# Criss-cross attention: most row tiles applied among the value products, and most of the next image loaded there

## The diff under test

Row tiles are applied two at a time behind each value tile from the 21st on, in four PSUM banks of their own; 24 of the 32 have been applied with the last value tile, and 8 follow it. The value tiles get three banks instead of four. The four sets of row probabilities are turned behind value tiles 17, 19, 23 and 27. Units 0 to 4 of the next image are loaded behind the stores of value tiles 22 to 30, units 5 and 6 behind the first four column loads. The largest values of units 0, 1 and 2 of the next image are searched among the column tiles, of 3, 4 and 5 among the query products and of 6 and 7 behind them. The softmax steps with the exponential come one pair of value tiles earlier.

```diff
-    EXP_AT = 5
+    EXP_AT = 4
-    BEHIND_V = [("col", 0), ("x", 0), ("col", 1), ("x", 1), ("col", 2), ("x", 2), ("col", 3), ("x", 3), ("x", 4)] + \
-        [("col", n) for n in range(RING, HALF // 2)] + [("x", 5), ("x", 6)]
+    LOAD_AT_TILE = {22: 0, 24: 1, 26: 2, 28: 3, 30: 4}
+    BEHIND_V = [("col", n) for n in range(RING)] + [("x", 5), ("x", 6)] + \
+        [("col", n) for n in range(RING, HALF // 2)]
-    SETS_AT = (24, 28)
+    SET_BEHIND = {17: 0, 19: 1, 23: 2, 27: 3}
+    ROWS_FROM = 20
+    ROWS_BESIDE = 2 * (HALF - ROWS_FROM)
+    ROW_BANKS = 4
-    EARLY_AMAX = 1
+    LARGEST_AT_COLUMN = {8: 0, 16: 1, 24: 2}
+    LARGEST_IN_QK = {1: 3, 3: 4, 5: 5}
+    LARGEST_LATE = (6, 7)
...
-        S_BANK, V_BANK, QK_BANK, PT_BANK = 0, 4, 6, 4
-        V_BANKS = 4
-        OUT_BANKS = (0, 1, 2, 3, 6, 7)
-        OUTS = len(OUT_BANKS)
+        S_BANK, V_BANK, QK_BANK = 0, 4, 6
+        V_BANKS = 3
+        COL_BANKS = (0, 2, 6)
...
+        def out_bank(i):
+            return i % ROW_BANKS if i < COL_FROM else COL_BANKS[(i - COL_FROM) // 2 % 3] + i % 2
...
         def pt_bank(g):
-            return S_BANK + g if g < 2 else PT_BANK + g % 2
+            return 7 if g < SETS else 4 + g % 2
...
             def next_unit(b, m, i):
                 sp.wait_ge(out_mm, b * TILES + ROWS * (i + 1))
+                sp.wait_ge(v_stored[i], b * (ROWS * 64) + ROWS * 64)
                 load(b + 1, 1 - m, i)
...
+                    if following and t in LOAD_AT_TILE:
+                        next_unit(b, m, LOAD_AT_TILE[t])
...
-                v_tiles(b, EARLY, SETS_AT[0])
-                pe.wait_ge(probs, b * 2 + 1)
-                transposes(0)
-                v_tiles(b, *SETS_AT)
-                transposes(1)
-                v_tiles(b, SETS_AT[1], HALF)
-                pe.wait_ge(probs, b * 2 + 2)
-                for g, (kind, n) in enumerate(APPLY):
-                    if 2 <= g + 1 < len(APPLY):
-                        transposes(g + 1)
...
+                for t in range(EARLY, HALF):
+                    v_tiles(b, t, t + 1)
+                    if t in SET_BEHIND:
+                        transposes(SET_BEHIND[t])
+                    if t >= ROWS_FROM:
+                        apply(2 * (t - ROWS_FROM))
+                        apply(2 * (t - ROWS_FROM) + 1)
+                transposes(SETS)
+                for i in range(ROWS_BESIDE, TILES):
+                    if i >= COL_FROM and i % SET == 0 and i // SET + 1 < len(APPLY):
+                        transposes(i // SET + 1)
+                    apply(i)
+                pe.wait_ge(added, b * TILES + TILES - 2)
...
-                    if i < EARLY_AMAX:
-                        amax_of_unit(i)
-
-                for i in range(EARLY_AMAX, UNITS):
-                    amax_of_unit(i)
+                    if i in LARGEST_IN_QK:
+                        largest(b, m, LARGEST_IN_QK[i])
+
+                for i in LARGEST_LATE:
+                    largest(b, m, i)
...
+                        if t >= ROWS_FROM:
+                            add_row(2 * (t - ROWS_FROM))
+                            add_row(2 * (t - ROWS_FROM) + 1)
...
+                    if following and t in LARGEST_AT_COLUMN:
+                        largest(b + 1, 1 - m, LARGEST_AT_COLUMN[t])
...
+            for i in LARGEST_AT_COLUMN.values():
+                largest(0, 0, i)
```

More of the change, by code:

```diff
@@ L208, in criss_cross @@
         v_lo = sem("v_lo")
-        v_stored = sem("v_stored")
+        v_stored = [sem(f"v_stored{i}") for i in range(UNITS)]
         col_loaded = [sem(f"col_loaded{i}") for i in range(RING)]
@@ L286, in whole @@
         def whole(g):
-            return pt_first[:, g] if g < 2 else pt_whole[:, g % 2]
+            return (pt_first if g < SETS else pt_whole)[:, g % 2]
         def placed_whole(g, a, k):
@@ L378, in image @@
                             sp.dma_start(v_dram[side, 2 * t + a, 0:HALF, :].rearrange("w (c s) -> w c s", c=CH),
-                                         v_tile(m, t)[first:first + HALF]).then_inc(v_stored, 16)
-                sp.wait_ge(v_stored, b * (HALF * 64) + HALF * 64)
-                sp.wait_ge(pt_lo, b * len(APPLY) + 2)
+                                         v_tile(m, t)[first:first + HALF]).then_inc(v_stored[t // ROWS], 16)
+                    if following and t in LOAD_AT_TILE:
+                        next_unit(b, m, LOAD_AT_TILE[t])
+                for part in v_stored:
+                    sp.wait_ge(part, b * (ROWS * 64) + ROWS * 64)
+                sp.wait_ge(pt_lo, b * len(APPLY) + SETS)
                 for what, n in BEHIND_V:
@@ L432, in v_tiles @@
                         pe.wait_ge(v_lo, b * HALF + t - V_BANKS + 1)
-                    elif t >= V_BANKS - 2:
-                        pe.wait_ge(qk_lo, b * UNITS + UNITS - (V_BANKS - 1 - t))
+                    elif t >= EARLY:
+                        pe.wait_ge(qk_lo, b * UNITS + UNITS - 1)
                     last = products(ps[:, V_BANK + t % V_BANKS, :],
@@ L476, in transposes @@
                     src = s_row if kind == "row" else s_col
-                    if g in (2, 3):
-                        pe.wait_ge(v_lo, b * HALF + HALF - V_BANKS + g % 2 + 1)
+                    pe.wait_ge(probs, b * 2 + (1 if kind == "row" else 2))
+                    if 1 <= g < SETS:
+                        pe.wait_ge(pt_out, b * len(APPLY) + g)
+                    elif g in (SETS, SETS + 1):
+                        pe.wait_ge(v_lo, b * HALF + HALF - 1 + g % 2)
                     for k in range(SET // 2):
@@ L483, in transposes, with apply @@
                     last.then_inc(pt_mm, 1)
-                v_tiles(b, EARLY, SETS_AT[0])
-                pe.wait_ge(probs, b * 2 + 1)
-                transposes(0)
-                v_tiles(b, *SETS_AT)
-                transposes(1)
-                v_tiles(b, SETS_AT[1], HALF)
-                pe.wait_ge(probs, b * 2 + 2)
-                for g, (kind, n) in enumerate(APPLY):
-                    if 2 <= g + 1 < len(APPLY):
-                        transposes(g + 1)
[L495 to L505, removed]
+                def apply(i):
+                    g, k = divmod(i, SET)
+                    kind, n = APPLY[g]
+                    t = SET * n + k
+                    if k == 0:
+                        pe.wait_ge(pt_hi, b * len(APPLY) + g + 1)
+                        pe.wait_ge(pt_lo, b * len(APPLY) + g + 1)
+                    if kind == "row":
+                        pe.wait_ge(v_lo, b * HALF + t + 1)
+                        if t >= ROW_BANKS:
+                            pe.wait_ge(added, b * TILES + t - ROW_BANKS + 1)
+                        v = v_tile(m, t)
+                    else:
+                        turn, place = divmod(t // 2, RING)
+                        if t % 2 == 0:
+                            pe.wait_ge(col_loaded[place], b * (HALF // 2 // RING * 16) + (turn + 1) * 16)
+                            if t < 4:
+                                pe.wait_ge(added, b * TILES + COL_FROM - 2 + t)
+                            elif t == 4:
+                                pe.wait_ge(pt_out, b * len(APPLY) + SETS)
+                            else:
+                                pe.wait_ge(added, b * TILES + COL_FROM + t - 4)
+                        v = v_ring[:, place, t % 2]
+                    for c in range(CH):
@@ L506, in image @@
                         if kind == "row":
-                            v = v_tile(m, t)
+                            dst = ps[:, out_bank(i), P * c:P * c + P]
                         else:
[L509 to L522, removed]
@@ L523, in image @@
-                        last.then_inc(out_mm, 1)
-                pe.wait_ge(added, b * TILES + TILES - 4)
+                            dst = ap(ps[:, out_bank(i), 64 * c:64 * c + 1], [(256, 2), (1, 64)])
+                        v_high_part, v_low_part = (v[:, c, P * part:P * part + P] for part in range(2))
+                        p_high, p_low = (pt[:, g % 2, part, k] for part in range(2))
+                        pe.matmul(dst, v_high_part, p_high, start=True, stop=False)
+                        pe.matmul(dst, v_high_part, p_low, start=False, stop=False)
@@ new lines, in apply @@
+                        last = pe.matmul(dst, v_low_part, p_high, start=False, stop=True)
+                    last.then_inc(out_mm, 1)
+                for t in range(EARLY, HALF):
[10 more added lines that the diff above has]
+                    apply(i)
@@ L604, in image @@
                         split(b, m, split_for_v(2 * j + 4))
-                    if 2 * j in SETS_AT:
-                        probabilities_out(SETS_AT.index(2 * j))
+                    if 2 * j + 1 in SET_BEHIND:
+                        probabilities_out(SET_BEHIND[2 * j + 1])
                     if j % 2 == 1:
@@ L618, in image @@
                         act.activation(s[:], s[:], ACT.Exp).then_inc(exped, 1)
-                for g in range(2, len(APPLY)):
```

(42 more changed lines are left out.)

## The program it belongs to

```python
q = jnp.einsum('bchw,oc->bohw', x, Wq) + bq[None, :, None, None]     # 64 channels
k = jnp.einsum('bchw,oc->bohw', x, Wk) + bk[None, :, None, None]     # 64 channels
v = jnp.einsum('bchw,oc->bohw', x, Wv) + bv[None, :, None, None]     # 512 channels
e_h = jnp.where(diag, NEG_INF, jnp.einsum('bchw,bcgw->bhwg', q, k))  # along the column
e_w = jnp.einsum('bchw,bchu->bhwu', q, k)                            # along the row
att = jax.nn.softmax(jnp.concatenate([e_h, e_w], axis=3), axis=3)
out_h = jnp.einsum('bcgw,bhwg->bchw', v, att[..., :h])
out_w = jnp.einsum('bchu,bhwu->bchw', v, att[..., h:])
return gamma[0] * (out_h + out_w) + x
```

## The kernel as it stood

| | before |
|---|---|
| median of three runs | 3431.18 us (3427.5 to 3438.31) |
| the profiled execution, its own time | 3429.63 us |
| its span in the profile | 3427.8 us |
| TensorE (PE) busy | 3074.1 us, 90% |
| VectorE (DVE) busy | 2292.3 us, 67% |
| ScalarE (ACT) busy | 1955.8 us, 57% |
| GpSimd (POOL) busy | 1410.9 us, 41% |
| DMA moved | 577.79 MB, mean 169 GB/s |
| mean granted TensorE clock | 0.975 |

### Profiler output for the unedited kernel

How to read it: one execution, slowest core, us unless ns; L and a number is a source line. 1 busy time by engine, 2 the same in 40 slices (tenths; PEclk the granted TensorE clock), 3 DMA queues, 4 the chain that set the end, 5 groups by cost and what they waited for, 6 DMA issues and landing times.

```text
span 3427.8 us, 68434 instructions
## 1 busy us (share of the span) xinstructions
PE 3074.1 (90%) x24064; PEld 2653.3 (77%) x24064; DVE 2292.3 (67%) x2809; ACT 1955.8 (57%) x3347; POOL 1410.9 (41%) x871
## 2 busy tenths in 40 slices
PE   5989989899898998989889898898989989899896
PEld 5787877878777787887878777787777877778776
DVE  6567675776757767577565775757667576575755
ACT  4646556465564655656556555565645656466563
POOL 4334344343444433443344533445334453344432
PEclk9999999999999999999999999999999999999998
DMA  5383563836539265492644927448274483735736
GB/s 151 79 271 109 173 208 85 292 88 182 192 91 308 70 196 178 94 316 64 210 161 91 317 65 227 147 108 295 66 242 133 123 276 71 260 114 140 254 77 219
DMA packets 526677, 577.79 MB, mean 169 GB/s; under 512 B 49632, under 2 KB 443360, under 8 KB 526304
## 3 DMA queue, kind: packets, MB, share of 16 engines
q1 hardware_dynamic: 505824, 539.41, 51.0%
q10 hardware_dynamic: 20480, 33.57, 3.8%
HBM read 270.80 MB, written 268.44 MB: 157 GB/s over the span
## 4 chain that ended last, share of the span: by engine, by line
PE 64%; issue 9%; DMA 8%; DVE 7%; ACT 5%; POOL 4%; ACTq 2%; SPq 1%; DVEq 0%; POOLq 0%
PE ps L416 15%; PE ps L417 14%; PE ps L418 14%; DMA v_ring<-v_dram 6%; PE ps L470 6%; PE ps L471 6%; PE ps L520 4%; PE ps L522 3%; PE ps L521 3%; POOL split_lo L314 2%; DVE xs L773 2%; ACTq L549 2%; ACT split_hi L542 2%; DVE split_lo L314 1%; DVE more_lo L314 1%
## 5 line engine op out<-in xcount | busy, mean ns | idle before, releaser
L314 POOL TENSOR_TENSOR split_lo<-xs,split_hi 128x1024 fp32r<-128x1024 f32 x288 | 753.0, 2615 | 1343.4 <-ACT split_hi L542 1335.2
L416 PE MATMUL ps<-wv_hi,split_hi 128*128 128x512 f32 x2048 | 819.6, 400 | 11.6 <-POOL split_lo L314 11.6
L723 DVE SCALAR_TENSOR_TENSOR v_rows<-ps,v_mul,v_rows 128x512 f16<-128x512 f32 x512 | 375.1, 748 | 675.9 <-ACT v_rows L601 672.0
L417 PE MATMUL ps<-wv_lo,split_hi 128*128 128x512 f32 x2048 | 814.4, 398 | 0.0
L418 PE MATMUL ps<-wv_hi,split_lo 128*128 128x512 f32 x2048 | 806.3, 394 | 0.0
L601 ACT ACTIVATE v_rows<-ps,v_mul 128x512 f16<-128x512 f32 x512 | 346.4, 683 | 412.1 <-PE ps L418 410.9
L542 ACT ACTIVATE split_hi<-xs 128x1024 fp32r<-128x1024 f32 x368 | 386.3, 1054 | 337.2 <-PE ps L418 250.5
L520 PE MATMUL ps<-pt,v_ring 128*128 128x128 f16 x2048 | 377.7, 228 | 123.8 <-DMA v_ring<-v_dram 110.2
L783 DVE SCALAR_TENSOR_TENSOR xs<-ps,out_mul,xs 128x512 f32<-128x512 f32 x512 | 365.8, 779 | 177.8 <-PE ps L522 176.9
L416 PEld LDWEIGHTS ps<-wv_hi,split_hi 128*128 128x128 f32 x2048 | 387.2, 189 | 112.0 <-DVE v_rows L723 18.5
L418 PEld LDWEIGHTS ps<-wv_hi,split_lo 128*128 128x128 f32 x2048 | 384.5, 188 | 98.0
(11 more groups left out here) (94 smaller groups left out, 6234.5 us busy)
## 6 DMA issues: line engine op xcount, KB each, us to landing
xs<-x_dram SPq DMA_DIRECT2D x256, 512.0 KB, 8.8
v_dram<-v_rows SPq DMA_DIRECT2D x2048, 64.0 KB, 2.1
v_ring<-v_dram SPq DMA_DIRECT2D x256, 512.0 KB, 5.6
out_dram<-xs SPq DMA_DIRECT2D x256, 512.0 KB, 7.1
k_high<-k_high ACTq DMA_DIRECT2D x128, 128.0 KB, 2.5
k_low<-k_low ACTq DMA_DIRECT2D x128, 128.0 KB, 2.8
wv_t_sb<-wv_t_dram SPq DMA_DIRECT2D x1, 1024.0 KB, 7.2
wv_sb<-wv_dram SPq DMA_DIRECT2D x1, 1024.0 KB, 10.7
```

The source lines that it names most:

```text
L314: eng.tensor_tensor(by_row(slot("lo", s)), x_tiles(m, rows_of(s)), by_row(slot("hi", s)).bitcast(F32), ALU.subtract).then_inc(lo_split_poo ...
L416: pe.matmul(dst, lh, rh, start=(c == 0), stop=False)
L417: pe.matmul(dst, lh, rl, start=False, stop=False)
L723: dve.scalar_tensor_tensor(out=v_tile(m, t)[:, :, P:2 * P], in0=v_bank(t), scalar=v_mul[:, 0:1], in1=v_tile(m, t)[:, :, 0:P], op0=ALU.mult ...
```

## Timing with the edit

Run time went up by 8.3%.

| | before | changed |
|---|---|---|
| median | 3434.74 us (four runs, 3427.5 to 3441.95) | 3723.53 us (four runs, 3710.87 to 3726.07) |
| ratio to before | | 1.0833, 95% interval 1.0798 to 1.0869 |
| span of the profiled execution | 3427.8 us | 3719.4 us |
| mean granted TensorE clock | 0.975 | 0.944 |

The kernel is 289 us slower, 18 us an image. The head of the changed kernel's page (busy us, share, instructions) shows hardly more work: VectorE is busy for 2278.3 us where it was 2292.3. TensorE's 3191.2 us against 3074.1 hold matmuls that ran at a lower clock.

What follows compares the result with a forecast made beforehand. TensorE was taken to bound the value products; behind them, VectorE's pace bounded row tiles and value loads the columns. Terms -1 + 0 + 2.5 + 0.5 = +2 us an image, +32 us over 16: 3463 us, between 3365 and 3515.

Steps and rivals of the forecast that it cites:

- Rows: Moving 22 row tiles ahead of the last value product saves a 1.88 us wait, half taken back by transposes: about -1 us.
- Softmax: During the softmax sums, three value banks instead of four cost perhaps 0.5 us an image.
- Columns: Among the column tiles, shorter load waits (-7 us) and three added searches (+6.9 us) leave the time even.
- shorter waits (-7): At the column loads, five units leave the queue; the 7 us wait falls to some 3, smaller ones by about 3.
- three searches (+6.9): Three searches for the largest value, 2.29 us each, among the column tiles on an engine then without slack: +6.9 us.
- Query products: Three searches instead of one among query and key products: of 4.6 us more on busy VectorE, 2.5 us show.

## Review

### Why the prediction was wrong

The prediction was 3463 us, a loss of 32 us; the kernel took 3723.5 us, a loss of 289 us. The direction held, but partly by luck: the loss that was forecast came from the query products, and the larger losses, in the softmax and behind the last value, were put at 0.5 us and at nothing.

The main cause of the outcome is that row tiles were taken from a place where they had cost little. Behind the last value tile they ran while the last values were stored and read back. With the row tiles moved ahead and the searches, the loads and the fourth value bank as before, the tail (row tiles behind the last value, wait ahead of the columns, and columns) lost 16.45 us of rows and shrank by only 3.9 us, for waits of 12.6 us an image came in their place; ahead of the last value TensorE paid for the moved tiles in full (the value stage grew from 85.80 to 103.05 us even where the softmax held up no value tile). The 12.6 us are some 200 us over 16 images (an estimate), of which the early loads give back 106 us: without them the kernel took 3830.0 us.

The loss of 289 us, with the gain of the early loads in it, splits by runs into three parts. With the searches for the largest value alone put back the kernel took 3592.3 us, 131 us less. The softmax now has to be done when TensorE reaches value tile 17 (counted from 0): with its two sums cut short as well, the kernel took 3509.9 us, 82 us less again. The remaining 75 us to before are the moved row tiles, less what the early loads gain.

- **Rows, forecast -1 us an image.** The step was that TensorE pays ahead of the last value about what VectorE paid behind, and that a wait goes. The first half holds: value stage and rows behind together grew from 108.84 to 114.51 us, and 4.84 of these 5.67 us went when the softmax's sums were cut short, which leaves +0.8. The saving of 1 us did not show.
- **Softmax, forecast +0.5 us.** This failed by ten times. I put the cost down to the missing value bank and took it for small. The row tiles need the probabilities at value tile 20, so the softmax was drawn two value tiles earlier, to where ScalarE is late (its biases and exponentials) and VectorE then works for 9 us without a value tile. One small step of it, the sum of the row and column totals, now falls into a GpSimd instruction and takes 2.2 us where it took 0.19. TensorE waited 3.9 us in every image, and the first half dozen matmuls behind the wait ran at half speed, 0.43 us apart instead of 0.23. The fourth bank given back alone changed nothing of it: the same 4.0 us then stood ahead of the transposes of the probabilities, and the kernel took 3754.5 us. A fourth bank and later transposes together were not run.
- **Columns, forecast 0.** This step failed most. First wait and columns together cost +8.1 us, from 34.37 to 42.51. The forecast let shorter waits (-7) pay for three searches (+6.9). The gain from the early loads was right: with the loads put back the two took 49.89 us, 7.4 more. The searches cost only 2.3 (40.18 us with them put back). What was not in the sum at all are the 12.6 us from above, 34.37 to 46.96: I counted the 23 us of row tiles behind the last value as a price, while they were also a cover. Together that is +7.5; the rest of the 8.1 is left open, as the runs were not made one on top of the other. I had then taken the wait of 7.7 us ahead of the first columns for the loss. With the first four column loads reading other data, and three of them issued ahead of the last value store, it fell to 3.0 us and the time did not change (3596.3 against 3592.3 us), since waits came back at the fourth and fifth pair.
- **Query products, forecast +2.5 us.** The step was that about half of two more searches, 4.6 us, would fit into waits of a VectorE that was busy for 9.84 and 9.43 of 10 us. They fitted into none: +4.4 us there and +0.6 us in the scores, and with the searches put back both stages are at or below what they were. Over the products VectorE was idle for 3.1 us an image before and for 3.4 us in the changed kernel. TensorE's wait for the low splits was 7.5 us before, 72.2 us in the changed kernel and 7.9 us with the searches put back. (Five searches, not six, left the score products: seven lay there, two still do.)

The four terms as measured, +0.8, +4.8, +8.1 and +5.0, make the 18.8 us of an image but for rounding.

### What to carry to other kernels

Work that seems to cost time behind a store-and-reload may be the cover of that transfer: before moving it ahead, add up what must still be transferred after the last store, and at which rate the trace shows it moving. Here that left 3.9 us of 16.45 to win. When a stage is drawn earlier, follow the data that it needs and ask which engine must now deliver it by when; a spare buffer alone did not help against a result that was late. What a step costs depends on where it stands in its engine's order: two more searches of 2.3 us among the query products cost all of their time, on an engine that still had 3 us of waits there, and three among the columns, where it waited for data, cost 2.3 us of 6.9.

### What the runs showed of the hardware

TensorE's clock fell in waits that look harmless. Stretches of the changed kernel (PE busy, granted clock, DMA share, GB/s): after the wait ahead of the columns, 5.72 us, it was 0.50, the lower of its two levels, and 1.00 again by 1834 us; the same holds behind the wait of 3.87 us at value tile 17.

```profile
1828.00:1832.00 4.00, 3.03 (x29) 0.50 1.02 410
1834.00:1836.00 2.00, 2.00 (x40) 1.00 1.10 353
1752.00:1754.00 2.00, 0.00 (x0) 1.00 0.00 0
1755.00:1757.00 2.00, 2.00 (x5) 0.50 0.21 49
1758.00:1762.00 4.00, 4.00 (x21) 1.00 0.40 92
```

The Trainium skill, "TensorE: Matmul & The Clock Gate", section "Part 1: The HAM clock gate", says that the array falls to 1.2 GHz when it has been idle and comes back to 2.4 GHz when it has been busy; the trace agrees, with matmuls 0.43 us apart at the lower level and 0.23 us at the upper one.

A step of the softmax, the addition of two 128x32 tiles on VectorE (`mj_row`), took 2.21 us ahead of that wait (1750.30 to 1752.51), and 0.19 us in every image before the change. GpSimd's split of x ran from 1750.08 to 1752.46. Before first, then changed:

```profile
1617.13 0.19 DVE L754 TENSOR_TENSOR mj_row<-m_row,t_row 128x32 f32<-128x32 f32 x1
```

```profile
1750.30 2.21 DVE L792 TENSOR_TENSOR mj_row<-m_row,t_row 128x32 f32<-128x32 f32 x1
1750.08 2.38 POOL L323 TENSOR_TENSOR split_lo<-xs,split_hi 128x1024 fp32r<-128x1024 f32 x1 [2.44 <-ACT split_hi L566]
```

The Trainium skill, "SBUF — State Buffer", section "Who interferes with whom", says that a VectorE instruction with two inputs in SBUF and a GpSimd instruction that reads SBUF exclude each other for their whole length; the trace agrees, to within 0.05 us of GpSimd's end. With the two sums cut short the step met the end of another split (1872.88 to 1875.28) and took 1.11 us, to 1875.33. Drawing the softmax earlier moved this step into a split, and so lengthened the hold-up by 2.0 us; it took 2.20 or 2.21 us in every image of the changed kernel.
